# Gated cross-attention block on one Trainium2 core: order of the small loads, score banks and V loads at the start, order of three statistics steps at the end

**Profile.** How to read it: one execution, slowest core, us unless ns; L and a number is a source line. 1 busy time by engine, 2 the same in 40 slices (tenths; PEclk the granted TensorE clock), 3 DMA queues, 4 the chain that set the end, 5 groups by cost and what they waited for, 6 DMA issues and landing times.

```text
span 274.0 us, 8038 instructions
## 1 busy us (share of the span) xinstructions
PE 245.4 (90%) x2966; PEld 184.0 (67%) x2966; DVE 211.0 (77%) x618; ACT 163.0 (59%) x319; POOL 163.7 (60%) x311
## 2 busy tenths in 40 slices
PE   0358979899999999989999999999999999999995
PEld 0235556565666566656567689797887889897865
DVE  5778777899999999997948777869596858585432
ACT  5878785888888888896877552424233342423230
POOL 6888676687878776686895549392919050505110
DMA  4759997747776866640000000101010101000011
GB/s 116 196 136 208 218 210 203 189 107 205 177 221 147 211 154 160 151 69 6 8 6 2 4 0 0 39 2 38 2 38 0 42 0 38 2 16 22 7 33 38
DMA packets 48461, 23.46 MB, mean 86 GB/s; under 512 B 7680, under 2 KB 48296, under 8 KB 48424
## 3 DMA queue, kind: packets, MB, share of 16 engines
q1 hardware_dynamic: 47520, 22.77, 34.8%
q10 hardware_dynamic: 904, 0.19, 0.4%
HBM read 7.29 MB, written 2.10 MB: 34 GB/s over the span
## 4 chain that ended last, share of the span: by engine, by line
PE 54%; DVE 26%; ACT 5%; POOL 5%; issue 5%; DMA 2%; ACTq 1%; POOLq 0%; DVEq 0%
PE bank L1106 19%; DVE negmax L1317 12%; PE bank_max L1141 9%; PE bank L1016 6%; PE bank L1048 6%; DVE rest L1268 3%; PE bank L1083 3%; PE bank L1099 2%; PE bank L1059 2%; PE bank L1022 2%; DMA b_rows<-in_L_xattn_b_dram 2%; DVE hsum L1440 2%; DVE u L1432 2%; ACT stack L764 2%; ACT probs L813 1%
## 5 line engine op out<-in xcount | busy, mean ns | idle before, releaser
L1317 DVE TENSOR_REDUCE negmax<-bank 128x4 f32<-128x512 f32 x128 | 83.3, 678 | 10.0 <-PE bank L1016 9.8
L813 ACT ACTIVATE probs<-bank 128x512 f32<-128x512 f32 x128 | 71.8, 602 | 14.7 <-PE bank L1022 13.5
L1016 PE MATMUL bank<-stack 64*128 64x128 bf16 x512 | 52.1, 235 | 8.9 <-DVE negmax L1317 5.5
L1016 PEld LDWEIGHTS bank<-stack 64*128 64x128 bf16 x512 | 31.6, 101 | 30.8 <-DVE negmax L1317 18.9
L1106 PE MATMUL bank<-u_part,b_part 128*128 128x512 f32 x192 | 51.9, 398 | 0.1
L853 ACT ACTIVATE h<-bank,bi_col 128x512 f32<-128x512 f32 x32 | 22.1, 690 | 48.5 <-PE bank L1106 48.5
L1022 PE MATMUL bank<-stack 64*128 64x128 bf16 x512 | 48.7, 222 | 0.7 <-issue 0.4
L1440 DVE SCALAR_TENSOR_TENSOR hsum<-bank,nbi_col,h 128x512 f32<-128x512 f32 x32 | 23.7, 748 | 24.6 <-PE bank L1106 24.6
L1048 PE MATMUL bank<-probs,vpad 128*32 128x128 f32 x1024 | 41.9, 282 | 0.0
L1106 PEld LDWEIGHTS bank<-u_part,b_part 128*128 128x128 f32 x192 | 35.5, 188 | 8.2 <-ACT h L853 0.5
L648 POOL TENSOR_TENSOR x_part<-KV,x_part 128x512 fp32r<-128x512 f32 x8 | 10.4, 1301 | 50.9 <-ACT x_part L835 50.9
(11 more groups left out here) (135 smaller groups left out, 409.8 us busy)
## 6 DMA issues: line engine op xcount, KB each, us to landing
stack<-part SPq DMA_DIRECT2D x96, 128.0 KB, 3.0
KV<-in_ctx_dram SPq DMA_DIRECT2D x5, 512.0 KB, 4.5
X<-in_x_dram SPq DMA_DIRECT2D x7, 256.0 KB, 4.8
out_dram<-res SPq DMA_DIRECT2D x7, 256.0 KB, 2.3
KV<-in_ctx_dram SPq DMA_DIRECT2D x5, 256.0 KB, 5.6
stack<-bias_line SPq DMA_DIRECT2D x7, 48.0 KB
stack<-max_rows SPq DMA_DIRECT2D x13, 24.0 KB
X<-in_x_dram SPq DMA_DIRECT2D x2, 128.0 KB, 2.3
```

The source lines that it names most:

```text
L813: act.activation(probs[:, i % 4, :], sc2[i % 2][:, :], ACT.Exp).then_inc(s_exp, 1)
L1016: mm = pe.matmul(sc1[i % 2][:, j * 128:(j + 1) * 128], stack[at, s, h0 + 2 * j, q0:q0 + 128], stack[at, s, h0 + 2 * j, 512 + q0:640 + q0], ...
L1317: dve.tensor_reduce(negmax[:, p % 2, n % 2, 8 * (u // 2) + u % 2:8 * (u // 2) + u % 2 + 7:2], bank_cols(sc1[i % 2]), AX.X, ALU.max, negate ...
```

**Timings so far.**

| | us |
|---|---|
| three timed runs | 277.4, 278.7, 281.32 (median 278.7) |
| profiled execution | 275.81, of which its span is 274.0 |
| busy in the span: PE, DVE, ACT, POOL | 245.4, 211.0, 163.0, 163.7 |
| first row maximum starts | 18.55 |
| first exponential starts | 39.27 |
| attention in its steady rhythm | about 50 to 107 |
| experts alone | from about 160 |

**Task.**

```
# attention: query = layernorm(x), keys and values = halves of ctx (width 128 each), 16 heads of 8
logits = einsum('bhqd,bhkd->bhqk', Q * 8**-0.5, Kh) + b          # b: one bias per key
logits = logits + -1e12 * (key >= seq_len)
x = x + tanh(g_xattn) * (softmax(logits) @ Vh)
# experts: hidden = layernorm(x), 8 experts with rank-16 additions to one shared wi, top 2 of 8
inter = hidden @ wi.T + bi + (hidden @ lora_A[e].T) @ lora_B[e].T
out  += gate[e] * (relu(inter) @ wo.T + bo)
x = x + tanh(g_ffn) * out
```

**Change tried.**

1. The small loads move from ACT to SP, behind the first load of x: rows of `seq_len`, K, column of `seq_len` (one DMA where there were three), `b`, and then the rest. x of batch 4 (samples 12 to 15) goes out before the first `pair_to_stack`.
2. V of samples 0 to 19 is loaded apart (five loads), at rounds 1, 3, 5 and 7 where it was 1 and 2; K and x of a batch are issued at the start of an even round, no longer at its end.
3. First scores of samples 0 to 4 (`ALONE` = 5) are computed two units at a time into four banks, matmuls of the two units in turn, one on rows 0 to 63 of `stack` and one on rows 64 to 127.
4. Three fills of ones go from ACT to DVE, ACT's rest is put in another order, the two loads of the gates come later, `copy_max(0)` and `copy_max(1)` come some units later, and `first_rest` of pairs 4 and 5 one unit later. Constants on POOL (`vpad`, `zerosb`, `first`) are cleared after round 0's work.
5. `stats2_of(g + 5)` moves from the end of round g of the experts to between its second and third `sum_experts`; POOL's `residual(g + 5)` moves to the start of the round.

```diff
-        LINE_AT = {(0, 0, 2): 2, (0, 1, 2): 3, (1, 0, 1): 4, (1, 1, 0): 5, (1, 1, 3): 6, (2, 0, 1): 7}
+        LINE_AT = {(0, 1, 2): 3, (1, 0, 1): 4, (1, 1, 0): 5, (1, 1, 3): 6, (2, 0, 1): 7}
...
             load_x(0)
+            sp.dma_start(seq_row[:, :], seq_len.rearrange("b o -> o b").to_broadcast([128, B])).then_inc(s_seq, 16)
             load_k(0)
+            sp.dma_start(seq_col[:, :], seq_len.rearrange("(i b) o -> i b o", i=1).to_broadcast([PARTS, B, 1])).then_inc(s_col, 16)
+            sp.dma_start(b_rows[:, :], b.rearrange("(o k) -> o k", o=1).to_broadcast([PARTS * B, S])).then_inc(s_b, 16)
...
+            load_x(4)
             pair_to_stack(0, 0)
             pair_to_stack(0, 1)
+            pair_to_stack(0, 2)
             bias_to_stack(sp, 0)
-            pair_to_stack(0, 2)
+            load_v(0, 4)
...
             for q in range(PAIRS + 1):
+                if q in (0, 2):
+                    load_k(q // 2 + 4)
+                elif q // 2 + 4 < len(BATCHES) and q % 2 == 0:
+                    load_kv(q // 2 + 4)
+                if q // 2 + 5 < len(BATCHES) and q % 2 == 0:
+                    load_x(q // 2 + 5)
...
-                if q in (1, 2):
-                    load_v(4 * q, 4 * q + 4)
+                if q in (1, 3, 5, 7):
+                    load_v(2 * q + 2, 2 * q + 6)
...
         def _(act):
-            for i in range(PARTS):
-                act.dma_start(seq_col[B * i:B * (i + 1), :], seq_len).then_inc(s_col, 16)
-            act.dma_start(seq_row[:, :], seq_len.rearrange("b o -> o b").to_broadcast([128, B])).then_inc(s_seq, 16)
-            act.dma_start(b_rows[:, :], b.rearrange("(o k) -> o k", o=1).to_broadcast([PARTS * B, S])).then_inc(s_b, 16)
...
-                        if (i, c) == (0, 3) and 0 <= q - 1 < PAIRS:
+                        if (i, c) == ((1, 0) if q == 1 else (1, 2) if q == 2 else (0, 3)) and 0 <= q - 1 < PAIRS:
                             copy_max(q - 1)
...
+            def scores_alone(m, c):
+
+                i, p, s, q0 = CH * m + c, m // 2, (m // 4) % SLOTS, (m % 4) * 128
+                if c == 0 and m % 2 == 0:
+                    pe.wait_ge(s_stack[p % len(s_stack)], stack_done(p))
+                if i == 2:
+                    pe.wait_ge(s_rest, LEAD)
+                if i >= 4:
+                    pe.wait_ge(s_max, i - 2)
+                for j in range(G):
+                    for k in range(2):
+                        at, h0 = score_rows(unit1(m, c + k))
+                        mm = pe.matmul(first_bank(m, c + k)[:, j * 128:(j + 1) * 128], stack[at, s, h0 + 2 * j, q0:q0 + 128],
+                                       stack[at, s, h0 + 2 * j, 512 + q0:640 + q0], start=True, stop=True)
+                        if j == G - 1:
+                            mm.then_inc(s_sc1, 1)
...
-                        if (i, c) == ((1, 1) if q == 0 else (0, 3)) and q + 3 < PAIRS:
+                        if (i, c) == ((1, 1) if q == 0 else (1, 0) if q <= LEAD else (0, 3)) and q + 3 < PAIRS:
                             first_rest(q + 3)
...
                 sum_experts(g, 1)
+                if g + 5 < GROUPS:
+                    for k in range(3):
+                        stats2_of(g + 5, k)
                 sum_experts(g, 2)
...
-                if g + 5 < GROUPS:
-                    for k in range(3):
-                        stats2_of(g + 5, k)
```

98 lines of the change are left out of this document (51 added, 47 removed).

**Outcome.** The edit saved 1.3% of the run time.

| | before | changed | ratio, 95% interval |
|---|---|---|---|
| first measurement | 278.05 us (277.04 to 281.32, 4 executions) | 272.99 us (272.19 to 275.62, 4) | 0.9873 [0.9835, 0.991] |
| repeated (a0_again) | 276.49 us (275.61 to 280.59, 33) | 276.22 us (272.45 to 280.27, 10) | 0.9915 [0.9875, 0.9955] |
| profiled execution | 275.81, span 274.0 | 272.73, span 270.9 | |

The medians hold all executions, while the ratios leave out those more than 1.5% above the fastest of their kernel, which in the second line are one of 33 before and five of the ten of the changed kernel. So the changed kernel is about 1% faster by the ratios, and over all ten executions of the repeat hardly at all (276.22 for 276.49), because they spread over 7.8 us. Several experiments are about that spread. It touches the term that the prediction had costed at nothing, the DMAs, and only a part of it is explained.

What follows compares the result with a forecast made beforehand. DVE's row maxima bound the attention and PE the experts; only ramp and seams could gain. Ramp 2.4 plus seams 1.35 gave 3.75 us, taking the median 278.7 to 274.9 us, range 271.8 to 278.2.

Steps and rivals of the forecast that it cites:

- Start: Start of the first maxima: 18.1 us instead of 18.55, a gain of 0.45 us, bounds nothing and 1.5.
- DVE's 20 maxima: Ramp, first to 21st maximum: 15.3 us of DVE work against 20.13, plus a 1.4 us stall for ACT.
- ACT: ACT's list in the ramp, once PE no longer stops DVE: first exponential at 35.9 us instead of 39.27.
- Interleaving: Lone first scores on PE: two units on opposite row halves cost what one does, ten double units of 0.55 us.
- The lead shrinks as PE becomes the limit: First full round after the 21st maximum: the lead falls from 3.9 over 2.7 to 2.0 us at the 27th.
- the ramp as a whole: Everything up to the 27th maximum: 2.4 us gained, the start's 0.45 included, bounds 0.4 and 6.75.
- DMAs at nothing: Moved loads cost nothing, as a pair's DMAs are issued about three rounds before they are read.
- Seams: Expert rounds: moving the statistics off three seams gains 3 x 0.45 = 1.35 us, bounds 0.9 and 1.35.
- The late clock: Rival: thinner PE work in the ramp delays the rise of PE's clock, three pairs more giving 284.8 us; chance 0.05.
- the prediction's own sign: Profile of PE's clock level: the forecast is wrong if the clock changes later than 44 us.
- DVE at its own bound: Rival: ACT keeps up, the 3.9 us lead at the 21st maximum stays, 5.75 us gained, 273.0 us; chance 0.17.
- Given back: Rival: late pair 1 or ACT's order cancels the ramp's gain, start and seams remain, 276.9 us; chance 0.2.

Runs made afterwards that it cites:

- a0_again: The changed kernel timed and profiled once more with nothing edited; median 276.22 us (10 executions), ratio 0.9915 to the kernel before.
- a4_act_fill: The changed kernel with one extra fill of 768 columns (about 0.8 us) on ACT in round 1; 275.92 us, ratio 0.9978 to the kernel before.
- d1_same_half: b5_behind_max with two units of the same half of the rows next to each other in the lone first scores; 273.87 us, ratio 0.9909.
- b5_behind_max: The changed kernel with each even round's loads of K, V and x issued behind the previous pair's row-maxima DMA; 272.74 us, ratio 0.9870.
- a1_seams_back: The changed kernel with the experts' statistics back at the end of rounds 0 to 2 and POOL's residual behind make_base; 276.39 us, ratio 0.9951.
- c3_seams_back: b5_behind_max with the experts' statistics and residual put back where the kernel before had them; 274.96 us, ratio 0.9955 to the kernel before.
- a2_loads_end: The changed kernel with the loads of K, KV and x back at the end of an even round, V still apart; 274.96 us, ratio 0.9931.
- c1_start: b5_behind_max with the seq_len column loaded on ACT's queue and one copy of ones moved behind first_rest(2); 272.23 us, ratio 0.9847.

**Why the prediction was right, and where it was not.**

274.9 was predicted; the first measurement gave 272.99, and the repeat lies on both sides of it. That the absolute time fits is partly luck. The forecast started from a median of three executions, 278.7, while the 33 of the repeat give 276.49; the first measurement's difference of 278.05 - 272.99 = 5.1 us has this scatter in it. Against the profiled time, which the sum was made for, it is 275.81 - 3.75 = 272.06 predicted and 272.73 measured: a gain of 3.1 where 3.75 was worked out, and 275.81 - 273.39 = 2.4 in a0_again.

**Start: wrong in sign.** Predicted 18.1 for the first maximum, 19.16 measured. I had put `first_part(0)` at 7.6; it came at 8.88. The prediction looked at ACT's and SP's lists and passed over two things on DVE: the wait for the column of `seq_len` (1.69 us, cast at 5.44 instead of 4.06 in the kernel before), and that operations between SBUF tiles can stretch beside POOL (two `xhat` take 1.51 us, in the kernel before 0.70; a copy of ones 1.23). The rows:

```profile
5.44 0.15 DVE L1316 CAST seq_colf<-seq_col 96x1 f32<-96x1 int32 x1 [1.69 <-DMA seq_col<-in_itok_Bx_dram]
...
6.59 1.51 DVE L1291 TENSOR_SCALAR xhat<-X,mv,qmul 128x128 f32<-128x128 f32 x2
```

I had named the longer list of DVE as the lower bound (gain nothing). The measured loss of 0.6 lay below that bound, which should have been open to the other side. PE's first scores, put at 17.9, were indeed there between 17 and 18 us.

**DVE's 20 maxima: right.** From the first to the 21st maximum 16.7 us were predicted (34.8 - 18.1), 16.5 measured (35.68 - 19.16). DVE's waits for PE in this stretch are 0.2 us. Two errors of the sum cancel: the wait of `rest` for ACT's part was 0.5 us instead of 1.4, and DVE's own work 15.8 us instead of 15.3.

**ACT: right.** First exponential 35.9 predicted, 35.97 measured, though ACT started its `first_part(2)` a microsecond later than I had put it (19.35 for 18.3), so its list was a microsecond shorter than my sum. a4_act_fill confirms that it is the list that counts there (+0.9 for 0.8).

**Interleaving: right in size, wrong in cause.** Double units take 0.61 us, 0.55 were predicted. But the turn has no part in it, and PE's shorter time a smaller one (0.2 to 0.8 of 2.1 to 2.5 us, d1_same_half); four banks, with PE's list by pairs of units, make the rest.

**The lead shrinks as PE becomes the limit: right.** 3.0 us at the 21st, 2.8 at the 25th and 2.5 at the 27th maximum, where 3.9, 2.7 and 2.0 were predicted; 2.4 us were taken for the ramp as a whole, and 2.5 is what it brought here, 2.0 in a0_again and 1.9 in b5_behind_max. The 2.4 held 0.45 for the start, which was a loss of 0.6: the maxima made good for it.

**DMAs at nothing: the step that failed.** "A pair's DMAs are issued about three rounds before they are read" was true of the pair's parts (their landing rose from 3.0 to 4.1 us without anyone waiting), but I did not cost the DMAs of the maxima, which are read about five microseconds after they go out. Those of the ramp are on ACT's queue; everything behind them moved forward and they did not, and the first of them stalled PE for 4.86 and 3.87 us in two of the profiled executions. Those of the later even rounds the change put behind the loads in SP's queue, which costs 0.6 us of the lead in the first profile, nothing in a0_again, and 1.70 us of waiting plus a fall of the clock in a1_seams_back. The prediction asked how long before its use a transfer is issued, and answered it for one kind of DMA only.

**Seams: right in place, 0.25 too high against the kernel before.** 1.35 predicted, 1.1 between the two kernels' traces, 1.5 by taking the edit back. The second and third seams gave 0.44 and 0.42 (0.45 predicted). The first gave 0.26: a score of the expert selection on DVE that takes 0.19 us elsewhere took 1.22, while POOL did the `residual` that the change had moved there, and `mask_u` starts 7.65 us into the round, 0.85 later than in the third round:

```profile
167.49 1.22 DVE L1423 TENSOR_TENSOR score<-lexp,lmax 128x32 f32<-128x32 f32 x1
```

```profile
167.40 1.26 POOL L648 TENSOR_TENSOR X<-X,KV 128x512 f32<-128x512 f32 x1
```

In c3_seams_back, with `residual` at its old place, the same operation takes 0.19. No run moves `residual` alone.

**The rivals.** The late clock did not come as it was meant: the level rose at 42.0 us in the first profile and at 44.2 in a0_again (by the prediction's own sign, later than 44), where it was about 44 before, and these 2 us are worth 0.5 us of the lead. What the rival had not asked is whether the level falls again later, as it did in a1_seams_back. DVE at its own bound came halfway: the 21st maximum is 3.0 us earlier, but DVE's waits for PE between it and 50 us are 2.9 us as before. "Given back" is what the repeated runs resemble, by a mechanism that I had only as a late pair 1.

**What to carry to other kernels.**

When a change makes a stage earlier, list every small transfer that this stage reads and ask for each how long before its use it is issued: those with a few microseconds' margin become the new limit, and they show in the spread of single executions before they show in one profile. Put bulk loads behind such a transfer in a queue, not ahead, and look at what else stands ahead of it: here a weight load whose issue took 1.87 us did the same harm. And where a producer and a consumer meet at two buffers, try more buffers before making the producer faster: here PE's time per unit was worth 0.2 to 0.8 us and two more banks, filled by pairs of units, nearly two.

**What the runs showed of the hardware that I had not expected.**

- A DMA of 24 KB (the first pair's maxima, on ACT's queue) reached its semaphore for the last time 2.9 to 5.4 us after its issue in twelve executions and 7.8 in two others (30.12 to 37.92; 29.21 to 36.99), one of seven arrivals trailing the others by 3 to 4 us, since eight of its 48 data packets ran that much later than the rest. In SP's queue such a DMA took 4.2 to 5.3 us behind three loads (changed kernel; up to 6.5 in a1_seams_back) and 2.2 to 3.4 ahead of them (b5_behind_max).
- After a wait of 1.70 us of PE among dense work the granted clock read 0.5 from 65.52 to 68.93 us, and the same sixteen matmuls took 1.08 us instead of 0.64 (a1_seams_back).
- PE paused 0.7 to 1.2 us between two matmuls with no wait in its list, at the same place of the program in four profiled executions (a0_again, a2_loads_end, c1_start, d1_same_half) and not in two others of nearly the same list (changed, b5_behind_max).
- One DMA in place of three of the same column of 96 numbers arrived at 5.42 us instead of 4.04 (issued at 2.19 instead of 0.73 to 1.72), and issuing it first of all, at 0.73, changed that by 0.1 us.
- At the lower clock level, eight matmuls of 64 rows and 128 columns take 0.62 us when the two groups of four lie on opposite halves of the rows, in turn or one group after the other, and 1.03 when they lie on the same half.
- DVE's copy of 1024 fp32 columns takes 0.68 us alone and up to 1.23 and 1.36 beside a TENSOR_TENSOR of POOL (changed kernel, 18.01, with POOL's `xhat` at 17.62 for 1.07 us; b5_behind_max, 18.02); the expert selection's 32 columns take 0.19 and 1.22. A row maximum out of PSUM keeps its 0.68 beside the same operations (97 of them in the changed kernel, none over 0.69). The Trainium skill, "GPSIMD Engine Reference", section "1. Specifications", says that GpSimd shares its SBUF interface with VectorE and names as the cases of contention instructions in a two-port mode or with two SBUF inputs; the trace agrees for the score, which has two inputs; in which mode the copy ran no run shows.
